# Layers: the gelus follow the next turn's exponentials, the flipped copy of pair 5 goes to VectorE, and the shift for a later slot moves by two turns

**Profile.** How to read it: one execution, slowest core, us unless ns; L and a number is a source line. 1 busy time by engine, 2 the same in 40 slices (tenths; PEclk the granted TensorE clock), 3 DMA queues, 4 the chain that set the end, 5 groups by cost and what they waited for, 6 DMA issues and landing times. The chain is left out here.

```text
span 2776.7 us, 46592 instructions
## 1 busy us (share of the span) xinstructions
PE 2349.8 (85%) x13516; PEld 1263.5 (46%) x13516; DVE 1919.2 (69%) x5286; ACT 1900.8 (68%) x4785; POOL 1538.3 (55%) x1356
## 2 busy tenths in 40 slices
PE   6999879989999899767777776676899898998997
PEld 3555535555555555412222222222455555555553
DVE  2333367767767677458988998898777677776773
ACT  3444357777777777567877687776677777777774
POOL 1222156555655565338777777686656555555552
PEclk9999989999999999968888898888899999999999
DMA  3000000000000000000000000000000000000000
GB/s 131 1 0 0 1 12 13 13 9 12 13 9 17 9 12 13 5 0 1 1 1 1 0 0 1 0 0 0 12 14 11 11 14 9 13 17 13 22 13 16
DMA packets 12196, 30.50 MB, mean 11 GB/s; under 512 B 2240, under 2 KB 2240, under 8 KB 11456
## 3 DMA queue, kind: packets, MB, share of 16 engines
q1 hardware_dynamic: 11968, 27.99, 3.6%
HBM read 9.11 MB, written 2.10 MB: 4 GB/s over the span
## 5 line engine op out<-in xcount | busy, mean ns | idle before, releaser
L496 POOL TENSOR_TENSOR arena<-arena 128x512 f32<-128x512 f32 x256 | 325.5, 1271 | 505.3 <-DVE arena L1452 505.3
L554 POOL TENSOR_TENSOR arena<-arena 128x512 f32<-128x512 f32 x256 | 329.6, 1305 | 125.2 <-ACT arena L1230 117.7
L509 POOL TENSOR_TENSOR P<-P,RS 128x512 f32<-128x512 f32 x256 | 266.9, 1042 | 157.9 <-DVE RS L1384 157.7
L1530 DVE TENSOR_TENSOR_SCAN arena<-arena,psum 128x512 f32<-128x512 f32 x256 | 310.9, 1215 | 3.2
L1102 ACT ACTIVATE arena<-psum 128x512 f32<-128x512 f32 x256 | 151.5, 592 | 221.4 <-PE psum L831 221.3
L905 PE MATMUL psum<-BS,tabs 96*128 96x512 bf16 x384 | 147.3, 445 | 183.7 <-DVE arena L1530 182.1
L973 PE MATMUL psum<-arena,first 128*128 128x512 f32 x512 | 291.3, 658 | 11.9 <-POOL arena L545 11.6
L1458 DVE TENSOR_REDUCE SM<-arena 128x8 f32<-128x512 f32 x256 | 175.2, 685 | 170.0 <-ACT arena L1102 159.6
L502 POOL TENSOR_TENSOR arena<-arena,SR 128x512 f32<-128x512 f32 x256 | 284.7, 1112 | 14.4 <-ACT SR L1112 13.5
L831 PE MATMUL psum<-rest,HA 128*128 128x512 f32 x512 | 266.6, 603 | 0.4 <-DVE HA L1372 0.4
L905 PEld LDWEIGHTS psum<-BS,tabs 96*128 96x128 bf16 x384 | 37.0, 102 | 381.3 <-DVE arena L1530 344.8
(11 more groups left out here) (219 smaller groups left out, 5943.2 us busy)
## 6 DMA issues: line engine op xcount, KB each, us to landing
arena<-arena SPq DMA_DIRECT2D x128, 128.0 KB, 2.3
rest<-in_rest SPq DMA_DIRECT2D x1, 4183.0 KB, 22.7
X<-in_x SPq DMA_DIRECT2D x1, 2048.0 KB, 10.8
out<-X SPq DMA_DIRECT2D x8, 256.0 KB, 2.3
first<-in_first SPq DMA_DIRECT2D x1, 1445.5 KB, 6.4
tabs<-in_tabs SPq DMA_DIRECT2D x1, 1216.0 KB, 13.3
```

Source lines behind the costliest of these rows:

```text
L496: nc.gpsimd.tensor_tensor(CQ[:, n % 2, :], CQ[:, n % 2, :], SQN[:, n % 2, :], ALU.add).then_inc(f_rope, 1)
L509: nc.gpsimd.tensor_tensor(p, p, RS[:, s, :, :].rearrange("p r t -> p (r t)").unsqueeze(2).to_broadcast([128, 4, 128]), ALU.mult).then_inc( ...
L554: nc.gpsimd.tensor_tensor(WU[:, k % DEEP, :], RG[:, k % DEEP, :], U[t.j % 2][:, k % 2, :], ALU.mult).then_inc(m_wu, 1)
L1530: v.tensor_tensor_scan(HS[:, k % DEEP, :], AB[:, k % DEEP, :], B_BANK[k % 2], 0.0, ALU.mult, ALU.add).then_inc(m_hs, 1)
```

**Timings so far.**

| what | value |
|---|---|
| time, median of 3 runs | 2776.19 us (2771.44 to 2776.75) |
| profiled execution | 2778.54 us |
| its span in the trace | 2776.7 us |
| PE busy over the span | 2349.8 us (85%) |
| VectorE (DVE) busy | 1919.2 us (69%) |
| ACT busy | 1900.8 us (68%) |
| GpSimd (POOL) busy | 1538.3 us (55%) |
| mean granted clock of PE | 0.924 |

**Task.**

```python
def _layer(x, wqkv, qs, ksc, wo, lg, lb, w1, b1, w2, b2):
    h = shift_token(x)                       # half of the features come from the token before
    q, k, v = jnp.split(h @ wqkv, 3, axis=-1)        # 8 heads of 64
    q = l2norm(q) * qs
    k = l2norm(k) * ksc
    q, k = rotary_xpos(q, k)
    o = local_attention(q, k, v)             # windows of 64, softmax over this window and the last
    x = x + o @ wo
    h = shift_token(x)
    h = layernorm(h) * lg + lb
    a, g = jnp.split(h @ w1 + b1, 2, axis=-1)        # 341 columns each
    x = x + (a * gelu(g)) @ w2 + b2
    return x
```

**Change tried.** The gelus move from place h = 19, the last of turn 4, into turn 5, behind the exponentials. The flipped copy of head pair 5 is taken from ACT in every slot and done by VectorE in turn 5, behind the reciprocals. The shifted tokens for the pair two slots on (`shift_ahead`) are made at h = 19 in place of h = 11.

```diff
@@ act_dense
                 if item(k, h, 1):
                     squares(k, *item(k, h, 1))
-                if k.post and h == 19:
-                    gelus(k)
                 if item(k, h, 7):
                     features(k, *item(k, h, 7))
@@ act_slot
                     if k.heads(g + 1):
                         exponentials(k, *k.heads(g + 1), 0)
                         exponentials(k, *k.heads(g + 1), 1)
-                    if k.heads(g):
+                    if k.post and g == 5:
+                        gelus(k)
+                    if k.heads(g) and g != 5:
                         flipped(k, *k.heads(g))
                     for h in range(4 * g, 4 * g + 4):
                         act_dense(k, h)
@@ VectorE
+            def flipped(k, m, g):
+                k.wait_ge(f_pv, 8, g - 1, slot=m)
+                k.wait_ge(f_ptp, 8, g + 1, slot=m)
+                v.tensor_copy(PT[:, g % 2, :], P_BANK).then_inc(f_pta, 1)
+
@@ dve_dense
-                if k.ahead and h == 11:
+                if k.ahead and h == 19:
                     shift_ahead(k)
@@ dve_slot
                     if k.heads(g + 1):
                         reciprocals(k, *k.heads(g + 1))
+                    if k.heads(g) and g == 5:
+                        flipped(k, *k.heads(g))
                     dve_dense(k, 4 * g + 2)
                     dve_dense(k, 4 * g + 3)
```

**Outcome.** The changed kernel takes 2701.43 us (median; 2696.49 to 2703.91) where the kernel before takes 2776.47 us: 75 us less.

What follows compares the result with a forecast made beforehand. PE was taken to set the pace in the layer passes; 2.6 - 1.6 us plus 1.5 us of clock over 30 slots gave 75 us, less a little for queues without slack: about 68 us, so 2708 us, range 2688 to 2746.

Steps and rivals of the forecast that it cites:

- stood 2.59 us in each of 30 slots: Ahead of the weighing of head pair 5, PE waits for ACT's copy; moving it to VectorE gives back 2.6 us a slot.
- The new wait for the first gelu: At the gate's third tile, PE stalls about 1.6 us because four exponentials now stand ahead of the gelus.
- The clock: Behind the hole it falls to 0.75 for some 6.1 us; 1.5 us a slot returns if it stays up, held likelier.
- The moved shift is worth nothing by itself: On VectorE, the moved shift only fills idle time, so its move alone gains nothing.
- The norms come early enough: Behind the late gelus and table load, the norms are in time for PE's transposes, with little to spare.
- the forecast's terms: Per slot with attention and feed forward: 2.6 - 1.6 = 1.0 us, and 1.5 us more if the clock stays up.

**Why the prediction was right, and where its steps were off.**

**The main cause is the place of the gelus.** The forecast said that PE, which sets the pace, stood 2.59 us in each of 30 slots because ACT took three gelus between two table loads (1.28 us each) ahead of the exponentials and the copy of head pair 5. This holds. With the gelus alone put back the whole gain was lost: 1.0014 of the time before, with a hole of 2.91 us. With the gelus back and the copy freed from them altogether the kernel took 0.9863 of it, because PE then stood 1.99 us one step later, for features that ACT still held behind them. With the gelus and the shift moved and the copy left on ACT it took 0.9763, against 0.972 for the whole change. The gelus' move with neither of the others was not run, so its own worth is not split off exactly.

**The new wait for the first gelu was sized rightly.** Four exponentials (4 x 0.39 = 1.56 us) now stand ahead of it, and 1.6 us of new waiting was forecast. From the start of turn 5 to the gate's third tile PE took 2.76 us before and takes 4.29 us after, 1.53 us more. It takes 4.29 us in every kernel that has the gelus there, with the shift at h = 11, 19 or 23, whatever PE waits for in between; in the changed kernel 0.53 us of waiting at the transposes is therefore hidden in it, and only 0.98 us is put down to the gelu.

**The clock was sized rightly on average, from one slot.** 1.5 us a slot was forecast to come back if the clock stayed up. PE's busy time in the two passes fell by 42.1 us for the same matmuls, 1.4 us a slot, and the stretch behind the wait reads 1.00 where it read 0.75. Of a gain of 88.2 us in the passes, nearly half is thus clock and not waiting. The slot that the forecast was read from lay near the middle: behind the same hole of 2.59 us turn 6 took 5.2 us in 7 of the 30 slots, at a clock of 1.00, 6.5 to 6.8 us in 15, and 8.0 to 8.1 us in 6 (the last slot of each pass has a shorter turn). The Trainium skill, page "TensorE: Matmul & The Clock Gate", Part 1, says that "the default state is throttled, and activity releases the throttle". By that rule a hole can cost twice, and the trace agrees: 2.59 us of waiting, then between nothing and 3 us of slow matmuls.

**"The moved shift is worth nothing by itself" was wrong.** It was argued only from the idle time of VectorE where the shift goes, not from the place it leaves. There VectorE was full (with the shift put back it paused for 0.20 us in the 10 us ahead of turn 4), and the shift, 2.1 us long at that place, put turn 3's products back, then POOL's scaling, so that PE waited 0.7 us at the transposes of turn 4. Turn 4 takes 5.98 us before and 5.07 us after, 0.91 us a slot and 24.9 us over 30 slots. With the shift alone put back the kernel took 0.9789 of the time before, against 0.972; its gelu wait of 1.73 us then stood whole, and PE's clock fell behind it in 10 of 30 slots (0.52 for 3.4 us) in place of 3. With the shift alone moved in the kernel before, the ratio was 0.9981: turn 5 took back a third of what turn 4 gave, as the shift at h = 19 holds up VectorE's products for turn 5, and the hole of 2.59 us stayed. Within the change that delay is hidden in the wait for the gelu. What the move is worth depends on what else is there.

**"The norms come early enough" missed a neighbour.** The transposes that need the norms did not wait long, but the scores ahead of them wait 0.46 us for the features, copied by ACT ahead of the norms and behind the second table load. Turn 6 takes 5.82 us in 25 of 30 slots. Without this wait and at full clock it takes 5.07 us, as it does in the slots in which slow matmuls have already held PE back past the features: 0.75 us a slot given back.

That the sum came out near (68 us forecast, 75 us measured) is in part luck, as these two misses nearly cancel: 0.91 us gained and 0.75 us lost a slot that the sum did not have. In the slot at 690 to 730 us turns 4 to 6 went from 20.75 to 17.91 us, 2.84 us less; over all 30 slots they went from 610.2 to 529.2 us, 2.70 us a slot, where the forecast's terms gave 2.5 us and give 2.66 us with the two misses put in. That is 81.0 us of the 88.2 us of the passes; the other 7 us lie in other turns. The medians differ by 75 us. Of the difference to the passes 4.8 us lies in the untouched block between the passes, which took from 698.0 to 709.7 us over the profiled executions with no trend that the edits explain, and 2.0 us ahead of the first pass; the remainder is scatter between executions (the profiled one was the fastest of the changed kernel's, 2696.49 us).

**What to carry to other kernels.**

Where an engine works through its instructions in order, put a burst with table loads around it behind whatever the busiest engine needs next, and then look at every item behind the burst, not only the one named as the releaser: freeing one exposes the next. When an operation is moved, read the place it leaves as well as the place it goes to. And price a hole of TensorE with the granted clock of the stretch behind it, over many slots and not one; here the clock was nearly half of the gain.

**What the runs showed of the hardware.**

Behind waits of 2.59, 1.99 and 1.73 us the granted clock of the next stretches was 0.75, 0.73 and 0.52 in the slots read for it; the last is the lower of its two levels, 1.2 GHz in place of 2.4. Behind waits of 1.32 and 0.98 us it was 1.00. But the length of the wait alone does not decide it. Behind 2.59 us the clock stayed at 1.00 in 7 of 30 slots. Behind the wait for the gelu the four hidden matmuls took about 3.6 us, twice their time, in 3 of 30 slots of the changed kernel (waits of 0.98 and 1.31 us), in 3 with the shift at h = 23 (1.29 and 1.32 us), in 10 with the shift at h = 11 (1.73 us), and in 10 with the copy left on ACT (mostly 0.9 to 1.0 us). What else decides it stays open.

A table load took 1.28 us, and the next instruction started 0.02 us behind it. The Trainium skill, page "ScalarE: Activation LUTs", section "What ACT_TABLE_LOAD costs", gives about 1283 ns for the load, with which the trace agrees. It adds a drain of about 1380 ns to every switch; here none shows, as the load starts at 702.24 us, 0.01 us behind the end of the last exponential's accumulator read, and the measurement decides.

The two halves of the shift, L1371 and L1372, are VectorE copies from SBUF to SBUF, and their time depends on GpSimd. In the traces of the kernel before, of the changed one and of those with the shift back at h = 11 and at h = 23, a half that starts with no GpSimd instruction running takes 0.41 to 0.43 us. A half that starts while one runs ends 0.27 to 0.29 us behind the end of that instruction, each time: in the changed kernel GpSimd's scaling ran from 700.21 to 701.40 us, and L1372, begun at 700.51, ended at 701.68. So the place of the shift also sets its length, in nearly all slots: 2.1 us at h = 11, 1.6 us at h = 19, where it still meets GpSimd at work, and 0.84 us at h = 23, where it does not. No run changed GpSimd's work alone.
